# Splitting expert weight pieces four per pair, and asking for the first block's weights earlier

### What does this kernel compute?

```python
def _L0_cond_ref(x, subject_id, weight, bias):
    W = weight[subject_id]                    # one 256x256 matrix per sample
    b = bias[subject_id]
    return jnp.einsum('bnh,boh->bno', x, W) + b[:, None, :]
def _L0_attn_ref(x, wqkv, wo):               # 16 heads of 64, rope, causal
    qkv = jnp.einsum('bsh,hf->bsf', x, wqkv)...
    ...
    return jnp.einsum('bsf,fh->bsh', ctx, wo)
...
x = x + _L0_attn_ref(_L0_cond_ref(x, itok_B_0_7, L0_cond_weight, L0_cond_bias), ...)
x = x + _L0_ffn_ref(_L0_cond2_ref(x, itok_B_0_2, ...), ...)   # cond2: gated FFN, ffn: mixture of experts
```

### What was edited?

There are four buffers for the pieces instead of three, and four pieces go with each of the first twelve pairs instead of three with sixteen. In SyncE's turn for pair 13, behind its condition matrices, come the stores of the last four pieces and the loads of the first block's expert weights; in its turn for pair 14, behind the condition matrices, the rows of zeros. The work after the pairs falls away but for the final waits.

```diff
-        e_raw = [sb(f"e_raw{k}", [P, 512]) for k in range(3)]
...
+        NE = 4
+        e_raw = [sb(f"e_raw{k}", [P, 512]) for k in range(NE)]
...
+        LAST = SPLIT // NE
+        assert SPLIT % NE == 0 and LAST + 2 < PAIRS
+
         def split_of(p):
 
-            return range(max(0, 3 * (p - 1)), max(0, min(3 * p, SPLIT)))
+            return range(max(0, NE * (p - 1)), max(0, min(NE * p, SPLIT)))
...
                 def piece_load(n):
-                    if n >= 3:
-                        piece_store(n - 3)
-                    dst = e_raw[n % 3][:, :]
+                    if n >= NE:
+                        piece_store(n - NE)
+                    dst = e_raw[n % NE][:, :]
...
                     for n in split_of(p):
                         piece_load(n)
-
-                sp.wait_ge(a_zero, 2)
-                sp.dma_start(scr[2][N:N + P, 0:D], xT[:, 0, N:N + D]).then_inc(e_zero, 16)
-                sp.dma_start(scr[2][N:N + P, D:], xT[:, 1, N:N + EM]).then_inc(e_zero, 16)
-                sp.dma_start(scr[3].rearrange("(t p) d -> p t d", p=P), bcast(xT[:, 0, N:N + D], 1, PAIRS + 1)).then_inc(e_zero, 16)
-                sp.wait_ge(a_slots, 1)
-                sp.wait_ge(a_wlo, 4)
-                sp.wait_ge(a_wvlo, 2)
-                e = sp.value_load(block_expert[0:1, 0:1], min_val=0, max_val=E2 - 1)
-                load_expert(sp, io, e, b_ws, b_w)
-                for p in (PAIRS,):
-                    for n in split_of(p):
-                        piece_load(n)
-                for n in range(SPLIT - 3, SPLIT):
-                    piece_store(n)
-                for k in range(3):
-                    sp.wait_ge(e_out[k], 32 * len(range(k, SPLIT, 3)))
+                    if p == LAST + 1:
+                        for n in range(SPLIT - NE, SPLIT):
+                            piece_store(n)
+                        sp.wait_ge(a_slots, 1)
+                        e = sp.value_load(block_expert[0:1, 0:1], min_val=0, max_val=E2 - 1)
+                        sp.wait_ge(a_wlo, 4)
+                        sp.wait_ge(a_wvlo, 2)
+                        load_expert(sp, io, e, b_ws, b_w)
+                    if p == LAST + 2:
+                        sp.wait_ge(a_zero, 2)
+                        sp.dma_start(scr[2][N:N + P, 0:D], xT[:, 0, N:N + D]).then_inc(e_zero, 16)
+                        sp.dma_start(scr[2][N:N + P, D:], xT[:, 1, N:N + EM]).then_inc(e_zero, 16)
+                        sp.dma_start(scr[3].rearrange("(t p) d -> p t d", p=P),
+                                     bcast(xT[:, 0, N:N + D], 1, PAIRS + 1)).then_inc(e_zero, 16)
+
+                for k in range(NE):
+                    sp.wait_ge(e_out[k], 32 * len(range(k, SPLIT, NE)))
                 sp.wait_ge(e_zero, 48)
```

More of the change, by code:

```diff
@@ L226, in attention0 @@
         ctxT = sb("ctxT", [P, QF // P, P])
-        e_raw = [sb(f"e_raw{k}", [P, 512]) for k in range(3)]
-        e_hi = [sb(f"e_hi{k}", [P, 512], F32R) for k in range(3)]
-        e_lo = [sb(f"e_lo{k}", [P, 512], F32R) for k in range(3)]
+        NE = 4
+        e_raw = [sb(f"e_raw{k}", [P, 512]) for k in range(NE)]
+        e_hi = [sb(f"e_hi{k}", [P, 512], F32R) for k in range(NE)]
+        e_lo = [sb(f"e_lo{k}", [P, 512], F32R) for k in range(NE)]
         NS = BLOCKS * SLOTS
@@ L268, in attention0 @@
             "a_trp_ready", "a_trp_copied", "a_ctx_ready", "a_ctx_copied", "a_out_ready", "a_out_added"))
-        e_in = [sem(f"a_expert_piece{k}_in") for k in range(3)]
-        e_out = [sem(f"a_expert_piece{k}_out") for k in range(3)]
+        e_in = [sem(f"a_expert_piece{k}_in") for k in range(NE)]
+        e_out = [sem(f"a_expert_piece{k}_out") for k in range(NE)]
         e_his, e_los, e_zero = (sem(n) for n in ("a_expert_piece_hi", "a_expert_piece_lo", "a_zero_rows_out"))
         XA = 2 * P
+        LAST = SPLIT // NE
+        assert SPLIT % NE == 0 and LAST + 2 < PAIRS
         def split_of(p):
-            return range(max(0, 3 * (p - 1)), max(0, min(3 * p, SPLIT)))
+            return range(max(0, NE * (p - 1)), max(0, min(NE * p, SPLIT)))
         def piece_in(n):
@@ L320, in piece_store @@
                     for part, t in enumerate((e_hi, e_lo)):
-                        sp.dma_start(piece_out(n, part), t[n % 3][:, :].bitcast(F32)).then_inc(e_out[n % 3], 16)
+                        sp.dma_start(piece_out(n, part), t[n % NE][:, :].bitcast(F32)).then_inc(e_out[n % NE], 16)
                 def piece_load(n):
-                    if n >= 3:
-                        piece_store(n - 3)
-                    dst = e_raw[n % 3][:, :]
+                    if n >= NE:
+                        piece_store(n - NE)
+                    dst = e_raw[n % NE][:, :]
                     if n % 6 >= 4:
                         dst = dst.rearrange("p (j d) -> p j d", d=D)
-                    sp.dma_start(dst, piece_in(n)).then_inc(e_in[n % 3], 16)
+                    sp.dma_start(dst, piece_in(n)).then_inc(e_in[n % NE], 16)
                 for p in range(PAIRS):
@@ L397, in step @@
                         pool.wait_ge(e_his, n + 1)
-                        wait(pool, e_out[n % 3], 32 * (n // 3))
-                        pool.tensor_tensor(e_lo[n % 3][:, :], e_raw[n % 3][:, :],
-                                           e_hi[n % 3][:, :].bitcast(F32), ALU.subtract).then_inc(e_los, 1)
+                        wait(pool, e_out[n % NE], 32 * (n // NE))
+                        pool.tensor_tensor(e_lo[n % NE][:, :], e_raw[n % NE][:, :],
+                                           e_hi[n % NE][:, :].bitcast(F32), ALU.subtract).then_inc(e_los, 1)
                 steps(step)
@@ L617, in step @@
                     for n in split_of(i):
-                        act.wait_ge(e_in[n % 3], 16 * (n // 3 + 1))
-                        wait(act, e_out[n % 3], 32 * (n // 3))
-                        act.activation(e_hi[n % 3][:, :], e_raw[n % 3][:, :], ACT.Copy).then_inc(e_his, 1)
+                        act.wait_ge(e_in[n % NE], 16 * (n // NE + 1))
+                        wait(act, e_out[n % NE], 32 * (n // NE))
+                        act.activation(e_hi[n % NE][:, :], e_raw[n % NE][:, :], ACT.Copy).then_inc(e_his, 1)
                 steps(step)
```

### What did one profiled run look like?

How to read it: one execution, slowest core, us unless ns; L and a number is a source line. 1 busy time by engine, 2 the same in 40 slices (tenths; PEclk the granted TensorE clock), 3 DMA queues, 4 the chain that set the end, 5 groups by cost and what they waited for, 6 DMA issues and landing times. The chain is left out here.

```text
span 1568.5 us, 31647 instructions
## 1 busy us (share of the span) xinstructions
PE 1440.2 (92%) x11109; PEld 1272.3 (81%) x11109; DVE 918.9 (59%) x1796; ACT 672.1 (43%) x1393; POOL 639.7 (41%) x481
## 2 busy tenths in 40 slices
PE   5899999995999999999649999999998999899987
PEld 4788888885988889999638888888885788688776
DVE  5645445553888886433566777777766422367635
ACT  3366655555666664333223344433333211233354
POOL 3454445554777773000224555555534000122123
PEclk9999999997999999999579999999996999999978
DMA  6233344456544444000453555554326000120001
GB/s 228 68 133 127 128 141 149 149 174 246 172 162 162 162 162 150 1 1 3 167 219 92 136 136 136 134 134 104 55 31 186 0 1 1 27 72 23 2 8 48
DMA packets 105031, 165.93 MB, mean 106 GB/s; under 512 B 21017, under 2 KB 75266, under 8 KB 103726
## 3 DMA queue, kind: packets, MB, share of 16 engines
q1 hardware_dynamic: 91246, 145.00, 26.8%
q0 software_dynamic: 13632, 18.91, 7.1%
HBM read 120.52 MB, written 45.36 MB: 106 GB/s over the span
## 5 line engine op out<-in xcount | busy, mean ns | idle before, releaser
L745 PE MATMUL bank<-ring,x_hi 128*128 x284 | 120.6, 424 | 6.9 <-DVE x_lo L1527 6.9
L939 DVE TENSOR_TENSOR hl<-hf,hh 128x256 fp32r<-128x256 f32 x152 | 126.7, 833 | 0.2 <-ACT hh L908 0.2
L973 DVE TENSOR_TENSOR hf<-bank,ge 128x256 f32<-128x256 f32 x152 | 63.9, 420 | 103.6 <-ACT ge L915 102.0
L915 ACT ACTIVATE ge<-bank 128x256 f32<-128x256 f32 x152 | 58.4, 384 | 152.0 <-PE bank L747 151.8
L399 POOL TENSOR_TENSOR e_lo<-e_raw,e_hi 128x512 fp32r<-128x512 f32 x48 | 60.6, 1290 | 133.1 <-ACT e_hi L620 133.1
L746 PE MATMUL bank<-ring,x_hi 128*128 x284 | 113.1, 398 | 0.0
L747 PE MATMUL bank<-ring,x_lo 128*128 x284 | 113.0, 398 | 0.0
L1476 ACT ACTIVATE x_hi<-bank 128x256 fp32r<-128x256 f32 x71 | 27.3, 385 | 199.0 <-PE bank L1420 190.8
L745 PE MATMUL bank<-xgh,w0h 128*128 128x256 f32 x304 | 87.7, 289 | 22.0 <-DVE xgl L986 14.6
L377 POOL TENSOR_TENSOR qk<-rc,rs 128x512 f32<-128x512 f32 x64 | 81.3, 1281 | 63.2 <-DVE rs L685 61.9
L1336 POOL DMA_INDIRECT m_sums_even<-x_y,m_ids x36 | 62.5, 1737 | 79.0 <-DVE x_weight L1535 54.0
(11 more groups left out here) (394 smaller groups left out, 4538.5 us busy)
## 6 DMA issues: line engine op xcount, KB each, us to landing
ring<-m_split SPq DMA_DIRECT2D x8, 3072.0 KB, 10.8
m_split<-e_hi SPq DMA_DIRECT2D x48, 256.0 KB, 3.4
m_split<-e_lo SPq DMA_DIRECT2D x48, 256.0 KB, 3.7
w0s<-in_c_Wi SPq DMA_DIRECT2D x11, 1024.0 KB, 7.1
w1s<-in_c_Wi SPq DMA_DIRECT2D x11, 1024.0 KB, 7.1
w2s<-in_c_Wo SPq DMA_DIRECT2D x11, 1024.0 KB, 5.6
wsub<-in_c_wT SPq DMA_DIRECT2D x32, 256.0 KB, 3.4
e_raw<-in_m_guT SPq DMA_DIRECT2D x32, 256.0 KB, 4.3
```

The source lines that it names most:

```text
L745: pe.matmul(out, w[0], x[0], start=start, stop=False)
L915: act.activation(ge[f % 2][:, :], banks[f % 2][:, 0:SW], ACT.Gelu_apprx_tanh).then_inc(b_ge, 1)
L939: dve.tensor_tensor(hl[m % LAG][:, :], hf[m % 2][:, :], hh[m % LAG][:, :].bitcast(F32), ALU.subtract).then_inc(b_hl, 1)
L973: dve.tensor_tensor(hf[f % 2][:, :], banks[2 + f % 2][:, 0:SW], ge[f % 2][:, :], ALU.mult).then_inc(b_hf, 1)
```

### How fast was the old version?

| what | value |
|---|---|
| median of three runs | 1571.89 us (1571.66 to 1573.05) |
| profiled execution | 1570.6 us, span 1568.5 us |
| TensorE, VectorE, ScalarE, GpSimd busy | 92%, 59%, 43%, 41% of the span |
| attention stage, windows of 22 us from 62 to 348 us | TensorE busy 22.00 us in each; ScalarE 12.2 to 13.2, GpSimd 10.7 to 11.8; 132 to 157 GB/s |
| window 348 to 370 us | TensorE busy 19.64 us, 371 GB/s |
| window 370 to 392 us | TensorE busy 6.66 us, granted clock 0.72 |
| issue to landing, medians | `wsub` 3.4 us, high parts 3.4 us, low parts 3.7 us |

### Faster or slower?

New time over old: 1.0081, so slower.

| | before | after |
|---|---|---|
| median | 1572.05 us (1571.66 to 1573.05, 4 runs) | 1584.58 us (1582.43 to 1588.17, 4 runs) |
| profiled execution | 1570.6 us, span 1568.5 us | 1582.43 us, span 1580.5 us |
| ratio after / before | | 1.0081, 95% interval [1.0058, 1.0104] |

The change makes the kernel slower by 0.8%. The profiled execution is the fastest of the four after; its span is 12.0 us longer than that of before. The two longest of the four (1586.45 and 1588.17 us) had a mean granted clock of 0.949, the other two of 0.952 and 0.953; no trace of the longer two was kept, so the cause of their extra 4 to 6 us is not shown.

A forecast was written before the change was run, and what follows sets the result against it. The prediction took TensorE to bound the attention stage, with SyncE's queue just beside it at about 1 us of slack. Its terms, +7 + 5 - 3.8, gave about +8, so 1580 us, range 1568 to 1589.

The forecast's parts named there:

- The first step: Attention stage: a fourth piece lands condition loads 1.4 to 1.9 us later; TensorE waits in about eleven pairs, +7 us.
- The second step: Pair 14: expert weights ahead of its condition loads take about 8.5 us, costing one TensorE wait of 5 us.
- The gain at the end: Attention stage's end: without the last piece stores the barrier hangs on the last addition, -3.8 us.
- The predicted +8: Whole kernel: +7 for pieces, +5 for weights, -3.8 at the stage's end, about +8 us; slower had chance 0.70.
- The other outcome that the prediction named: Attention stage: condition loads still land in time, only the end counts, 1568 us; the forecast gave faster 0.17.

### Why was the prediction right in direction and range, and short in its sum?

The main cause of the measured loss is the order in SyncE's queue, and with it the time at which loads are issued: the change put piece traffic, and at one place 3 MB of expert weights, ahead of the condition matrices that TensorE needs next, in a stage where TensorE had no other slack. With the condition loads issued one pair earlier and everything else of the change kept, the kernel took 1568.54 us beside 1571.03 us for the kernel before; the change as it is took 1584.58 us beside 1572.05.

- The first step was that a fourth piece per pair makes TensorE wait a little for each pair's condition matrices. It held: the eleven steps from pair 2's condition to pair 13's grew by 6.42 us, estimated at +7, and by 5.4 us in a kernel with the four pieces but the weights issued late. The closeness is in part luck. The estimate had a slack of 1 us, read at one pair, and a delay of 1.4 to 1.9 us; over the eleven pairs the slack was 1.6 us in the mean and the loads landed 2.1 us later. The two misses nearly cancel. And the wait was not the same in each pair: the steps grew by 0.08 to 1.12 us.
- The second step was that the weights, issued ahead of pair 14's condition loads, cost one wait of TensorE. It held; 5 us were estimated, and 5.86 us of idle time and a step longer by 6.06 us were measured. The 5 us came from no sum, and the weights took 11.2 us from the first issue to the last landing, not 8.5.
- What failed is the sum there: it had no term for TensorE's clock. TensorE stood idle from 319.9 to 325.75 us; the granted clock was 0.50 to 0.54 from 324 to 331 us and 1.00 before and after, the two levels 1.2 and 2.4 GHz; the condition matmuls took 3.64 instead of 1.89 us, and the next step, without any wait, was longer by 2.55 us. The Trainium skill, page "TensorE: Matmul & The Clock Gate", section "Part 1: The HAM clock gate", says that the gate halves the array's clock when the array was idle; the trace agrees, with the nearly doubled duration. The waits of under 1 us at pairs 3 to 13, by contrast, left the mean granted clock from 62 to 306 us at 1.00.
- The gain at the end, from piece stores that no longer hold up the barrier between the stages, was predicted as 3.8 us and was 3.06. The prediction let the last store land 3.7 us behind its issue, which is the median of all such stores; this one landed 2.4 us behind it. And it left next to no time for the barrier itself: the next stage started 1.4 us behind that landing, and in the change, with no store left to wait for, 1.1 us behind the end of the last addition.
- The predicted +8 thus stands against a measured +12.5 of the medians. Of the 4.5 us between, 2.55 are the clock, about 1.1 the longer wait, and 0.7 the smaller gain, less 0.6 for the pieces; the rest, under 1 us, was not traced to a cause and is less than the change's executions differ among themselves (1582.43 to 1588.17 us).
- The other outcome that the prediction named, that the loads land in time and only the gain at the end counts, was priced at 1568 us. It did not happen in this change, but it is what the kernel does once the condition loads are issued a pair earlier: 1568.54 us.

The halves were also run apart. Four pieces per pair with the weights issued after the pairs took 1575.48 us (ratio to before 1.0026). So the place of the weights is the larger part of the loss: 0.0081 - 0.0026 of 1572, about 8.6 us with an uncertainty of some 4 us, beside the 6.06 + 2.55 of the trace. Early weights with three pieces per pair took 1589.52 us (ratio 1.0119), more than the whole change, since there the zero rows also fell just ahead of a condition load and cost a second wait of 4.09 us.

### What carries over to other kernels?

Before work is added to a queue that issues in program order, read the slack of every load behind it: here the loads of pairs 3 to 15 landed 0.7 to 2.0 us ahead of their use in a stage bound by TensorE, and overrunning that cost more than the 3 us that the change gained at the end. A load that an engine will need next goes ahead of bulk transfers that nobody needs soon; issuing it one pair earlier needed no further buffer here, and turned a loss of 12.5 us into a gain of 2.5. When a long wait of TensorE is priced, the stretch at the lower clock behind it belongs to the price, here 2.55 us on top of 6.06.

### What did the runs show of the hardware that was not expected?

The issue of a transfer itself got longer when much was already on its way. In the profile of the change, a condition load held SyncE's queue for 2.25 us right behind the 3 MB of weights and for 5.18 us behind the weights and the zero rows, against a median of 0.40 us. The landing, counted from the start of the issue, came later as well: a median of 8.6 us for the four loads of the last two pairs, instead of 3.3. The Trainium skill, page "DMA: Bandwidth & Descriptors", section "Queues, rings and completion order", says that descriptors of one issuing engine's ring are consumed in ring order on each of the 16 DMA engines; these landings agree with it, as the three loads of the weights landed at 318.7, 321.2 and 324.2 us and the two condition loads issued behind them at 324.9 and 325.7.
